# Matrix products in column tiles of 32, softmax sums by half of the queries, and normalisation shared by VectorE and GpSimd

### What is the reference?

```python
def attn(x, kernel, WO):                      # x: 16 x 2048 x 1024
    q = jnp.einsum('bsm,hmd->bhsd', x, kernel[0])    # 16 heads of 64
    k = jnp.einsum('bsm,hmd->bhsd', x, kernel[1])
    v = jnp.einsum('bsm,hmd->bhsd', x, kernel[2])
    attn = jax.nn.softmax(jnp.einsum('bhsd,bhtd->bhst', q, k) * (1.0 / (d * d * h)), axis=-1)
    out = jnp.einsum('bhst,bhtd->bhsd', attn, v)
    out = jnp.transpose(out, (0, 2, 3, 1)).reshape(b, s, d * h)
    return jnp.einsum('bsf,fm->bsm', out, WO[0])

def ffn(x, W_r, W_k, W_v, mu_r, mu_k):
    x_prev = x shifted by one position along the sequence, zero first
    xr = mu_r * x + (1.0 - mu_r) * x_prev
    xk = mu_k * x + (1.0 - mu_k) * x_prev
    r = jax.nn.sigmoid(jnp.einsum('btc,dc->btd', xr, W_r))
    k_act = jnp.square(jax.nn.relu(jnp.einsum('btc,dc->btd', xk, W_k)))
    return r * jnp.einsum('btc,dc->btd', k_act, W_v)

x = _layernorm(x + attn(x, kernel, WO))
x = _layernorm(x + ffn(x, W_r, W_k, W_v, mu_r, mu_k))
```

### Which lines change?

All products but the scores (keys `K`, values `V`, queries `Q`, `WO`, `R`, `FK`, `FV`, `ST`, the warm-up and `P`) are cut into four column tiles of 32 columns of the stationary operand, each writing 32 partitions of the result. The ones beside the values are gone: `P` now writes both heads' outputs into one bank (`PV`, four tiles: two of each head), and the sums into another (`DS`), where tile `c` holds the sum of head `c // 2` and of queries `256 * (c % 2)` onwards, 256 columns wide, on 32 equal partitions. The reciprocal is made straight from that bank on 128x256 elements. The multiplication is eight pieces of 32x256, four done by VectorE (source and result on different partitions) and four by GpSimd (same partitions). The ring of weights has 10 slots instead of 6. Constants of the planner follow, and the first loads are put in another order.

```diff
-NR = 6
-VW = 192
+NR = 10
+VW = 128
...
-        now["pe"] = max(now["pe"], at["exp", u, b]) + 0.98
+        now["pe"] = max(now["pe"], at["exp", u, b]) + 0.75
...
-            if hp:
-                until(("NM", u, hp - 1))
-            elif u:
-                until(("NM", u - 1, 7))
+            two = (u, hp - 2) if hp > 1 else (u - 1, hp + 6)
+            if two[0] >= 0:
+                until(("NM",) + two + (0,))
+                until(("NM",) + two + (1,))
             order.append(("N", u, hp))
-            at["pv"] = dve(now["pe"], 1.4)
-            at["rec", u, hp] = act(at["pv"], 1.85)
+            at["pv"] = dve(now["pe"], 0.7)
+            at["rec", u, hp] = act(now["pe"], 0.95)
...
-            later.append((("NM", u, hp), need, 1.4))
+            for half in (0, 1):
+                later.append((("NM", u, hp, half), need, 1.6))
...
-            quota = 8.0 if heavy else 7.0 if chain and chain[0][0] == "WO" else 4.0
+            quota = 8.0 if heavy else 7.0 if chain and chain[0][0] == "WO" else 5.0 if u in (4, NU - 1) else 4.0
...
+        def normed(eng, tok):
+            _, u, hp, half = tok
+            g = n["N", u, hp]
+            eng.wait_ge(rec_done, g)
+            eng.wait_ge(pv_ev, g)
+            if u:
+                eng.wait_ge(mm_done["WO"], n["WO", u - 1, 7, 1 if u - 1 in SPLIT else FULL])
+            for c in range(4):
+                w = 256 * (c % 2)
+                p = 64 * (c // 2) + 32 * (c % 2 if half else 1 - c % 2)
+                inst = eng.tensor_tensor(ABA[p:p + 32, hp * QT + w:hp * QT + w + 256],
+                                         TA[g % 2][p:p + 32, w:w + 256],
+                                         RC[g % 2][32 * c:32 * c + 32, :], ALU.mult)
+            inst.then_inc(norm_done[half], 1)
...
+                def mm4(out, lhsT, rhs, start, stop):
+                    for c in range(4):
+                        last = mm(out[32 * c:32 * c + 32], lhsT[:, 32 * c:32 * c + 32], rhs, start, stop, (0, 32 * c))
+                    return last
...
-                                    last = mm(out[:, :], WR[:, wb[0] + k * 128:wb[0] + (k + 1) * 128],
+                                    last = mm4(out, WR[:, wb[0] + k * 128:wb[0] + (k + 1) * 128],
                                               XTB[:, x:x + QT], k == 0, k == 7)
...
-                        for half, pv in ((0, PVA), (1, PVB)):
-                            if j == 0 and heads:
-                                pe.wait_ge(pvb_ev if half else pva_ev, heads)
-                            for e in range(2):
-                                kt = 2 * j + e
-                                c = (kt * NHP + hp) * VW + 64 * half
-                                last = mm(pv[:, :], VTB[:, c:c + 128],
-                                          PB[:, pb + 1024 * e + 512 * half:pb + 1024 * e + 512 * half + 512],
-                                          kt == 0, kt == NKT - 1)
+                        if j == 0 and heads:
+                            pe.wait_ge(pv_ev, heads)
+                        for e in range(2):
+                            kt = 2 * j + e
+                            for c in range(4):
+                                v = (kt * NHP + hp) * VW + 32 * c
+                                w = pb + 1024 * e + 512 * (c // 2)
+                                mm(PV[32 * c:32 * c + 32, :], VTB[:, v:v + 32], PB[:, w:w + 512],
+                                   kt == 0, kt == NKT - 1, tp=(0, 32 * c))
+                        if j == 0 and heads:
+                            pe.wait_ge(ds_ev, heads)
+                        for e in range(2):
+                            kt = 2 * j + e
+                            for c in range(4):
+                                w = pb + 1024 * e + 256 * c
+                                last = mm(DS[32 * c:32 * c + 32, 0:256], ONE[:, :], PB[:, w:w + 256],
+                                          kt == 0, kt == NKT - 1, tp=(0, 32 * c))
...
-                        act.wait_ge(pva_ev, n[tok])
-                        act.activation(DN[0:64, :], TA[i][64:128, :], AF.Ln)
-                        act.wait_ge(pvb_ev, n[tok])
-                        act.activation(DN[64:128, :], TB[i][0:64, :], AF.Ln).then_inc(a_step, 1)
...
-                        act.activation(DN[:, :], DN[:, :], AF.Exp, scale=-1.0).then_inc(rec_done, 1)
+                        act.activation(LD[:, :], DS[:, 0:256], AF.Ln).then_inc(ds_ev, 1)
+                        if n[tok] > 2:
+                            act.wait_ge(norm_done[0], n[tok] - 2)
+                            act.wait_ge(norm_done[1], n[tok] - 2)
+                        act.wait_ge(ds_ev, n[tok])
+                        act.activation(RC[n[tok] % 2][:, :], LD[:, :], AF.Exp, scale=-1.0).then_inc(rec_done, 1)
...
-                        dve.tensor_copy(TA[i][:, :], PVA[:, :]).then_inc(pva_ev, 1)
-                        dve.tensor_copy(TB[i][:, :], PVB[:, :]).then_inc(pvb_ev, 1)
+                        if n[tok] > 2:
+                            dve.wait_ge(norm_done[0], n[tok] - 2)
+                            dve.wait_ge(norm_done[1], n[tok] - 2)
+                        dve.tensor_copy(TA[i][:, :], PV[:, :]).then_inc(pv_ev, 1)
...
-                for key in first[1:]:
+                for key in first[1:6]:
                     load_w(key)
                 for t in range(1, NT):
                     load_x(0, t)
+                for key in first[6:]:
+                    load_w(key)
```

More of the change, by code:

```diff
@@ L101, in plan @@
     order = []
-    now = {"pe": 0.0, "act": 0.0, "dve": 0.0}
+    now = {"pe": 0.0, "act": 0.0, "dve": 0.0, "pool": 0.0}
     at = {}
@@ L148, in ready @@
         elif kind == "WO":
-            need = [("NM", grp[1], NHP - 1), ("XF", grp[1], grp[2] // 2)]
+            need = [("NM", grp[1], NHP - 1, 1), ("XF", grp[1], grp[2] // 2)]
         elif kind == "ST":
@@ L181, in flush @@
                 r = max(at[x] for x in need)
+                if tok[0] == "NM" and tok[3] == 1:
+                    if tok == force or r <= now["pe"] and now["pool"] <= now["pe"]:
+                        later.pop(i)
+                        order.append(tok)
+                        at[tok] = now["pool"] = max(now["pool"], r) + 3.0
+                        again = True
+                        break
+                    continue
                 if tok == force or r <= now["pe"] and now["dve"] <= now["pe"]:
@@ L478, in build_nc @@
         TA = [sbt("ta0", [128, QT], F32), sbt("ta1", [128, QT], F32)]
-        TB = [sbt("tb0", [128, QT], F32), sbt("tb1", [128, QT], F32)]
-        DN = sbt("dn", [128, QT], F32)
+        LD = sbt("ld", [128, 256], F32)
+        RC = [sbt("rc0", [128, 256], F32), sbt("rc1", [128, 256], F32)]
         SF = sbt("sf", [128, QT], F32)
@@ L486, in build_nc @@
         ONES = sbt("ones", [128, 128], BF16)
+        ONE = sbt("one", [128, 32], BF16)
         MUS = sbt("musb", [128, 18], F32)
         SQ = [pst("psa", [128, 1024]), pst("psb", [128, 1024])]
-        PVA = pst("pspva", [128, 512])
-        PVB = pst("pspvb", [128, 512])
+        PV = pst("pspv", [128, 512])
+        DS = pst("psds", [128, 512])
         BANK = [pst("psg0", [128, 512]), pst("psg1", [128, 512])]
@@ L506, in build_nc @@
         exp_done, R_ev, R_done = sem("exp_done"), sem("R_ev"), sem("R_done")
-        rec_done, rstd_done, a_step = sem("rec_done"), sem("rstd_done"), sem("a_step")
+        ds_ev, rec_done, rstd_done, a_step = sem("ds_ev"), sem("rec_done"), sem("rstd_done"), sem("a_step")
         sq_done, scaled_done = sem("sq_done"), sem("scaled_done")
@@ L513, in build_nc @@
         mean_ev, var_ev = sem("mean_ev"), sem("var_ev")
-        pva_ev, pvb_ev, norm_done = sem("pva_ev"), sem("pvb_ev"), sem("norm_done")
+        pv_ev = sem("pv_ev")
+        norm_done = [sem("norm_moved"), sem("norm_level")]
         ysq_done, y2sq_done, apply_done = sem("ysq_done"), sem("y2sq_done"), sem("apply_done")
@@ L587, in _ @@
                                     w = bass.AP(WR, wb[0] + k * 128, [[NR * 1024, 128], [wb[1] - wb[0], 2], [1, 128]])
-                                    last = mm(out[:, 0:256], XTB[:, x + i * 128:x + (i + 1) * 128], w,
+                                    last = mm4(out[:, 0:256], XTB[:, x + i * 128:x + (i + 1) * 128], w,
                                               k == 0, k == 7)
@@ L602, in _ @@
                             for k in range(k0, k1):
-                                last = mm(out[:, o0:o0 + c1 - c0], ONES[:, :], ch(XKA if x else RG, k, c0, c1),
+                                last = mm4(out[:, o0:o0 + c1 - c0], ONES[:, :], ch(XKA if x else RG, k, c0, c1),
                                           k == 0, k == 7)
@@ L612, in _ @@
                                 elif kind == "WO" and oc == 0:
-                                    pe.wait_ge(norm_done, n["NM", u, NHP - 1])
+                                    pe.wait_ge(norm_done[0], n["N", u, NHP - 1])
```

(54 more changed lines are left out.)

### Where does the old version spend its time?

The page is one execution under the profiler, slowest core; times in us unless marked ns, Lnnn a source line. Parts: engine busy times, 40 slices in busy tenths (PEclk is TensorE's granted clock), DMA queues, the critical chain, the costliest instruction groups (busy, mean ns, idle before and its releaser), DMA issues.

```text
span 1847.2 us, 32025 instructions; the slowest of 8 cores (1837.3 to 1847.2 us)
## 1 busy us (share of the span) xinstructions
PE 1684.7 (91%) x9418; PEld 775.5 (42%) x9583; DVE 1024.7 (55%) x1891; ACT 1282.4 (69%) x1543; POOL 86.2 (5%) x136
## 2 busy tenths in 40 slices
PE   6999998999999998999998999989998998898875
PEld 3444444443444332344343444543354434332554
DVE  3233336835594548464475553693669356845565
ACT  1465676788788867766656447778877887888543
POOL 2000000010000010001000000000100000000001
PEclk8999999999999999999999999999999999998998
DMA  9621235483423290223112214323442334231544
GB/s 159 143 58 14 62 72 140 115 166 120 132 75 98 75 210 20 79 61 112 52 47 80 69 36 136 99 88 90 114 121 81 95 107 125 63 89 57 162 135 149
DMA packets 92787, 180.36 MB, mean 98 GB/s; under 512 B 9680, under 2 KB 17872, under 8 KB 92624
## 3 DMA queue, kind: packets, MB, share of 16 engines
q1 hardware_dynamic: 66960, 121.67, 22.0%
q0 software_dynamic: 25664, 56.63, 14.8%
HBM read 169.88 MB, written 31.46 MB: 109 GB/s over the span
## 4 chain that ended last, share of the span: by engine, by line
PE 67%; DVE 11%; ACT 9%; issue 9%; DMA 3%; DVEq 0%; POOL 0%; ACTq 0%; SPq 0%; POOLq 0%
PE psg L556 36%; PE pspva L556 11%; PE pspvb L556 9%; PE psa L556 7%; PE psb L556 5%; ACT pb L686 4%; DMA xtb<-xT 2%; DVE sb L873 1%; DMA wsc<-wr 1%; DVE sa L855 1%; ACT sg L716 1%; ACT sg L714 1%; DVE sf L905 1%; DVE xka L883 1%; DVE ta L808 1%
## 5 line engine op out<-in xcount | busy, mean ns | idle before, releaser
L686 ACT ACTIVATE pb<-psa 128x1024 bf16<-128x1024 f32 x512 | 522.3, 1020 | 391.9 <-PE psa L556 385.4
L686 ACT ACTIVATE pb<-psb 128x1024 bf16<-128x1024 f32 x512 | 521.1, 1018 | 0.0
L556 PE MATMUL psg<-xtb,wr 128*128 128x512 bf16 (+1 forms) x1446 | 346.4, 374 | 17.3 <-DVE sf L919 6.4
L556 PE MATMUL pspva<-pb,vtb 128*128 128x512 bf16 x941 | 295.2, 389 | 25.5 <-DVE ta L808 12.3
L556 PE MATMUL pspvb<-pb,vtb 128*128 128x512 bf16 x998 | 303.9, 384 | 1.2 <-issue 0.2
L556 PE MATMUL psa<-qtb,ktb 64*128 64x512 bf16 x1024 | 201.4, 390 | 26.1 <-ACT pb L686 24.5
L556 PEld LDWEIGHTS psg<-xtb,wr 128*128 128x128 bf16 x1472 | 144.1, 99 | 182.2 <-issue 28.7
L556 PE MATMUL psb<-qtb,ktb 64*128 64x512 bf16 x1024 | 197.8, 381 | 21.4 <-ACT pb L686 18.9
L556 PE MATMUL psg<-xra,wr 128*128 128x512 bf16 (+1 forms) x688 | 155.1, 361 | 15.9 <-ACT sg L714 13.8
L556 PEld LDWEIGHTS pspvb<-pb,vtb 128*128 128x128 bf16 x1024 | 100.3, 99 | 126.9 <-issue 11.2
L556 PE MATMUL psg<-xka,wr 128*128 128x256 bf16 (+1 forms) x890 | 131.3, 293 | 9.2 <-DVE xka L886 2.7
(11 more groups left out here) (56 smaller groups left out, 1526.4 us busy)
## 6 DMA issues: line engine op xcount, KB each, us to landing
wr<-wsc SPq DMA_DIRECT2D x408, 256.0 KB, 2.7
y<-xT POOLq DMA_DIRECT2D x32, 512.0 KB, 6.7
wr<-wts POOLq DMA_DIRECT2D x56, 256.0 KB, 5.2
wsc<-wr SPq DMA_DIRECT2D x56, 256.0 KB, 3.9
outT<-y POOLq DMA_DIRECT2D x28, 512.0 KB, 5.2
xtb<-xT POOLq DMA_DIRECT2D x8, 1024.0 KB, 29.7
outT<-y POOLq DMA_DIRECT2D x8, 256.0 KB, 3.4
musb<-mus SPq DMA_DIRECT2D x1, 9.0 KB, 1.8
```

The lines of the kernel that those rows point to most:

```text
L556: return pe.matmul(out, lhsT, rhs, start=start, stop=stop, tile_position=tp, skip_group_check=True)
L686: act.activation(PB[:, pb + 1024 * e:pb + 1024 * (e + 1)], SQ[e][:, :], AF.Exp, scale=SCALE).then_inc(exp_done, 1)
```

### What were the times without the change?

| what | value |
|---|---|
| time, median of 3 runs | 1847.81 us (2028.5, 1847.81, 1846.46) |
| the profiled execution | 1848.75 us |
| its span on the slowest core | 1847.2 us (cores 1837.3 to 1847.2) |
| TensorE matmul busy | 1684.7 us, 91% |
| TensorE weight load busy (beside the matmuls) | 775.5 us, 42%, 9583 loads |
| ScalarE busy | 1282.4 us, 69% |
| VectorE busy | 1024.7 us, 55% |
| GpSimd busy | 86.2 us, 5% |
| share of TensorE in the chain that ended last | 67% |
| granted TensorE clock of that core | 0.979 of full speed |

### What was expected?

TensorE was taken to bound the kernel where the change acts, with matmuls busy 217 of 230 us in a middle stage. The sum was 1848 - 113 + 20 = 1755 us, range 1715 to 1860.

### Faster or slower?

Slower: a run takes 0.8% more time than it did.

The changed kernel took 1860.7 us, median of 12 runs (1855.1 to 1881.6), against 1848.75 us of the kernel before in the same comparison. The ratio is 1.008, with a 95% interval of 1.0056 to 1.0103: slower by 0.8%, where 5% faster was forecast.

What follows compares the result with a forecast made beforehand.

Steps and rivals of the forecast that it cites:

- The saving in the products with the values: Four products per block, without the columns of ones, fall from 0.87 to 0.65 us; 113 us over 512 blocks.
- I take back some 20 us: Allowance for stages with ScalarE close behind, the single bank's copy, sums awaiting the logarithm, and GpSimd's multiplies; +20 us.
- four multiplies ahead of each output projection: GpSimd's work before each output projection, counted within the 20 us taken back; no size of its own.
- They should cost what they did: All other products keep their columns; with four tiles side by side their cost stays unchanged.
- The rival named in the prediction: Eight instructions raise 256-column steps from 0.12 to 0.16 us; 4,000 steps lose 160 us, ending near 1915 us; slower: chance 0.22.
- ScalarE: Loses about 1.1 us for each of 64 head pairs, through fewer, narrower passes, and stays below TensorE.
- The single bank that waits for one copy: A bank now waiting for one copy, counted within the 20 us taken back; no size of its own.
- the logarithm of the sums: Sums wait for ScalarE's logarithm, counted within the 20 us taken back; no size of its own.

Runs made afterwards that it cites:

- the other reordering: Changed kernel with the loads of the last two pairs of residual channel rows put behind GpSimd's pieces of that query tile; ratio 0.9872 to the kernel before.

### Why was the prediction wrong?

The forecast was 1755 us, the time is 1860.7 us, outside of the range of 1715 to 1860 us and on the other side of before. The largest single cause is that GpSimd, which now makes part of the attention output, works in order and also issues transfers: what it had to make stood behind loads that waited, and TensorE waited for it.

- **The saving in the products with the values: right.** It was put at 113 us, from 0.87 us to 0.65 us in each of 512 blocks. The trace has 0.66 us, 108 us. Four column tiles do run side by side.
- **"I take back some 20 us": the step that failed.** This term of the sum was to cover all that eats into the saving. Measured, it is 120 us (1860.7 less 1848.75 - 108). It held GpSimd's part only as the work of four multiplies ahead of each output projection, and that work is 3.0 us. What cost the time was the place in the queue: the multiplies stood behind loads of the residual (the input that is added to the projection) that waited for outputs to land. Before the change TensorE waited 0.8 us for what those loads feed, so that the wait was all but free. Now TensorE waited 55.2 us for GpSimd on core 5, 29.2 us at one place. With nothing changed but the order of GpSimd's own queue the ratio to the kernel before fell from 1.008 to 0.984 (0.979 to 0.990), 44 us, and with its multiplies given to VectorE to 0.9895, 34 us.
- **The new order of the loads was not looked for.** New estimates in the planner moved three 1 MB loads ahead of an output and residual transfers. With that put back alone, the longest wait fell from 29.2 to 10.0 us, and the ratio from 1.008 to 1.0028, 10 us.
- **"They should cost what they did", said of all other products: wrong in size.** In the kernel before, column tiles alone for all products but the scores cost 1.57% (1.19 to 1.95), 29 us: 18 us of busy time, some 7 of them from steps of 256 columns that are 2 to 3 ns longer, and 15 us in which TensorE was idle with no releaser. The last are probably waits for instructions, of which 4.33 MB were moved instead of 1.44 MB; in the changed kernel with the projections at full width it was 2.23 MB, and such idle time 1.9 us.
- **The rival named in the prediction was wrong in its size too.** It gave a step of 256 columns in tiles 0.16 us for its eight instructions. It takes 0.121 us instead of 0.118; in the trace its weight loads run beside the matmuls.
- **ScalarE: right.** It lost 75 us of busy time (1282.3 to 1206.9) and TensorE's waits for its exponentials stayed at 44 to 45 us. The single bank that waits for one copy cost nothing either: that wait fell from 12.3 to 4.1 us. TensorE has no wait at all for the logarithm of the sums.

So of the 106 us between forecast and time the runs show 44 for the queue and 29 for the tiles, if the two simply add. The rest is no single step. With the queue in order, a core without a lowered clock took 1792.2 us, against 1843.3 us on such a core before: 51 us of the forecast 93 arrive. Its busy time was lower by 84 us and not by 108, and its idle time higher by 33 us, 22 of them without a releaser. The slowest core, which counts, took 1818 to 1824 us, because others ran at a granted clock of 0.81 for part of the time.

The sum of the changed kernel itself, on two cores without long stretches of low clock (1843.3 us before, 1845.4 us after): busy time -76.8 us, which is -108 us for the products with the values and +31 us for all others (dearer steps, 18 us where measured alone, and slower ones after the new waits, where 60 us around the longest one had a mean granted clock of 0.80 instead of 0.97, part of it at 1.2 GHz); idle time +78.9 us, of which GpSimd 55.2, idle without a releaser 19.0, the normalisation's statistics on VectorE 8.0, the first input 6.6, -8.5 and -8.2 for a shorter wait at the start and for the copy, and small ones for the rest. The difference is +2 us. The rest of the 12 us between the medians is in the spread: the slowest of eight cores counts, and they now lie 12 to 24 us apart in the runs near the median, where the profiled execution of before has 10 and most others of it have 4 to 14. That last point is read from the spans and was not tested. The deeper ring of weights and the other new constants of the planner were not tested by themselves either.

### What carries over to other kernels?

Before work is given to an idle engine, read what else stands in its queue: waits that cost nothing while only transfers stand behind them become waits of the critical path once its results are needed. An engine that is 5% busy has time to spare, but it need not be free at the moment that counts. And where a planner makes the order, look at the order that new estimates give, above all at large loads that move ahead of small transfers which somebody awaits.

### What did the runs show of the hardware that was not expected?

In some executions some cores, mostly in pairs, had a granted clock of 0.81 for 110 to 270 us, mostly near the start, on two cores at 1660 to 1800 us. Windows of the changed kernel's core 7 and then of core 4 in the same execution:

```profile
75.00:221.00 146.00, 145.51 (x2656) 73.93 (x2648) 46.80 (x86) 73.29 (x82) 21.88 (x32) 0.81 0.24 51
```

```profile
75.00:221.00 146.00, 143.57 (x3020) 76.23 (x3012) 52.42 (x93) 86.18 (x96) 22.04 (x31) 1.00 0.27 59
```

The clock is the third figure from the end. Core 7 did 2656 matmuls in the time in which core 4 did 3020, and ended 38 us later. TensorE of core 7 had been busy for 44 of the first 62 us, that of core 4 for 43. The granted 0.81 is neither of the two levels of 1.2 and 2.4 GHz (0.5 and 1). The four slowest of the twelve runs (1867.6 to 1881.6 us) are those with cores at a mean clock below 0.95. It was in no profiled core of the kernel before, of that kernel in column tiles, of the changed one with all multiplies on VectorE, or of the one with full-width projections, and in four to six cores of the others. With the input loads put back behind the residual, alone or together with the other reordering, all 14 runs have cores with a lower mean clock than the rest (0.946 to 0.966, in one run 0.80); these two variants were timed on another chip than the other four, but there the kernel before had a mean clock of 0.979 or more on every core in 12 of 13 runs. Why it comes was not found. The Trainium skill, TensorE: Matmul & The Clock Gate, in the warning under Seeing it yourself, tells of a limiter that takes a whole die to 13/16, 0.8125, once three of its cores run dense matmuls, and holds it while the load lasts. The level agrees; here it took two cores of a die and left two at full clock, and ended at 221 us with TensorE still busy throughout.

VectorE and GpSimd slow each other down in the multiplication of the attention output by the reciprocals of the sums, in pieces of 32x256. On core 5 of the changed kernel, four pieces each, first one engine after the other and then both at once:

```profile
224.20 3.06 POOL L576 TENSOR_TENSOR aba<-ta,rc 32x256 bf16<-32x256 f32 x4 [6.79 <-ACT rc L745]
227.27 1.71 DVE L576 TENSOR_TENSOR aba<-ta,rc 32x256 bf16<-32x256 f32 x4
...
247.56 3.02 DVE L576 TENSOR_TENSOR aba<-ta,rc 32x256 bf16<-32x256 f32 x4 [1.06 <-ACT rc L745]
247.60 3.58 POOL L576 TENSOR_TENSOR aba<-ta,rc 32x256 bf16<-32x256 f32 x4 [2.27 <-ACT rc L745]
```

VectorE took 1.71 us by itself and 3.02 us beside GpSimd; GpSimd took 3.06 us beside other work of VectorE and 3.58 us beside this one. Over the whole kernel a piece took VectorE 416 ns on the mean (402 to 423) where it did all eight, and 587 ns (411 to 903) where GpSimd did the other four. There the median is 420 ns, so that most pieces kept their speed and a part, those that overlap by the lines above, took up to twice as long. GpSimd took 851 ns on the mean. The Trainium skill, GPSIMD Engine Reference, Specifications, has the SBUF interfaces of GpSimd shared with VectorE, with contention for VectorE's instructions with two inputs from SBUF, as these are; the numbers agree. So half of the pieces saved VectorE less than a third of their time: 150.3 us for 256 pieces against 213.2 us for 512.
